# A recommendation tower on one core: two lookups by TensorE replaced with gathers by GpSimd, and the last reads shared differently

## The diff under test

In rounds 2 and 4 (counted from 0) the last of the ten on-chip tables is not looked up. GpSimd gathers its rows with two more indirect DMAs after the round's second chunk, TensorE transposes them after lookup 4 of the round, and ScalarE copies them into `vecs`; these rounds then alternate lookups and turns. All ids are still loaded in wide form for VectorE. The last round's reads of the first part were eight by SyncE and seven by GpSimd, and are now four by SyncE and eleven by GpSimd; those of the second part were eight by SyncE and seven by ScalarE, and are now five by each of SyncE, ScalarE and GpSimd, the last of these being the reads of tile 2. The waits are numbered anew to match (left out below where nothing else changes).

```diff
+GATHERED_IN = (2, 4)
...
+        EXTRA = X - 1
+
+        def looked_up_here(i, x):
+            return x != EXTRA or i not in GATHERED_IN
+
+        lookups = [(i, x) for i in range(PAIRS) for x in range(X) if looked_up_here(i, x)]
+
+        def number_of(i, x):
+            return lookups.index((i, x))
+
+        def number_before(i, x):
+
+            n = number_of(i, x) - 1
+            while n >= 0 and lookups[n][1] % 2 != x % 2:
+                n -= 1
+            return n if n >= 0 else None
...
+        FIRST_BY_SP = 4
+        LATE_BY_POOL = [(k, b) for k, b in last_reads if k == KT - 2]
+        LATE = [(k, b) for k, b in last_reads if k < KT - 2]
...
-                for k, b in last_reads[0::2]:
+                for k, b in LATE[0::2] if part else last_reads[0:FIRST_BY_SP]:
...
+                if i in GATHERED_IN and n == 1:
+                    k = GATHERED_IN.index(i)
+                    if k:
+                        pool.wait_ge(extra_turned, k)
+                    for h in range(TILES):
+                        nc.gpsimd.indirect_dma_start(
+                            out=extra_rows[:, h, :], out_offset=None, in_=table[ON_CHIP[EXTRA]],
+                            in_offset=bass.IndirectOffsetOnAxis(
+                                ap=ids_sb[:, i * TILES + h, ON_CHIP[EXTRA]:ON_CHIP[EXTRA] + 1], axis=0),
+                        ).then_inc(extra_landed, DMA)
...
-            for k, b in last_reads[1::2]:
+            for k, b in last_reads[FIRST_BY_SP:]:
                 to, source = last_diagonals(0)[b]
                 pool.dma_start(to, source).then_inc(last_by_pool_landed, DMA)
+            pool.wait_ge(last_written[1], DMA)
+            for k, b in LATE_BY_POOL:
+                to, source = last_diagonals(1)[b]
+                pool.dma_start(to, source).then_inc(late_by_pool_landed, DMA)
...
+            def turn_extra(i):
+                act.wait_ge(extra_turned, GATHERED_IN.index(i) + 1)
+                copy(vecs[:, :, G + 1 + EXTRA], turn_ps[:, 0:TILES].rearrange("d h s -> d (h s)")).then_inc(extra_moved, 1)
...
-            for k, b in last_reads[1::2]:
+            for k, b in LATE[1::2]:
                 to, source = last_diagonals(1)[b]
                 act.dma_start(to, source).then_inc(last_dots_landed[k], DMA)
-            act.wait_ge(last_by_pool_landed, len(last_reads[1::2]) * DMA)
+            act.wait_ge(last_by_pool_landed, len(last_reads[FIRST_BY_SP:]) * DMA)
             for k in range(KT - 1):
-                by_pool = sum(k == tile for tile, _ in last_reads[1::2])
-                act.wait_ge(last_dots_landed[k], (2 * TILE_DMAS - by_pool) * DMA)
+                by_others = sum(k == tile for tile, _ in last_reads[0:FIRST_BY_SP] + LATE)
+                if by_others:
+                    act.wait_ge(last_dots_landed[k], by_others * DMA)
+                if k == KT - 2:
+                    act.wait_ge(late_by_pool_landed, TILE_DMAS * DMA)
                 copy(dots_hi[:, k], dots[:, k]).then_inc(last_hi, 1)
...
-                        build_onehot(i, x)
+                        if looked_up_here(i, x):
+                            build_onehot(i, x)
...
+                if t == 1 and i in GATHERED_IN:
+                    pe.wait_ge(extra_moved, GATHERED_IN.index(i) + 1)
...
+            def turn_extra(i):
+                pe.wait_ge(turned_moved, i * ROW_CHUNKS + 1)
+                pe.wait_ge(extra_landed, (GATHERED_IN.index(i) + 1) * TILES * DMA)
+                for h in range(TILES):
+                    last = nc.tensor.transpose(turn_ps[:, h, :], extra_rows[:, h, :], ident[:])
+                last.then_inc(extra_turned, 1)
...
                 look_up(i, 4)
+                if i in GATHERED_IN:
+                    turn_extra(i)
                 look_up(i, 5)
                 turn(i, 1)
                 if i >= 2:
                     layer3(i - 2)
-                look_up(i, 6)
-                look_up(i, 7)
-                turn(i, 2)
-                look_up(i, 8)
-                turn(i, 3)
-                look_up(i, 9)
-                turn(i, 4)
+                if i in GATHERED_IN:
+                    for x in range(6, EXTRA):
+                        look_up(i, x)
+                        turn(i, x - 4)
+                else:
+                    look_up(i, 6)
+                    look_up(i, 7)
+                    turn(i, 2)
+                    look_up(i, 8)
+                    turn(i, 3)
+                    look_up(i, 9)
+                    turn(i, 4)
```

More of the change, by code:

```diff
@@ L73, in dlrm_tower @@
         rows = sb("rows", [P, ROW_BUFFERS, CHUNK, D])
+        extra_rows = sb("extra_rows", [P, TILES, D])
         ids_wide = sb("ids_wide", [P, IDS_BUFFERS, IDS_BATCH, NS], int32)
@@ L102, in dlrm_tower, with lookups_until @@
         ident = sb("ident", [P, P])
+        EXTRA = X - 1
[9 more added lines that the diff above has]
+            return n if n >= 0 else None
+        def lookups_until(i, x):
+            return sum(at <= (i, x) for at in lookups)
         look_ps = [ps(f"look_ps{b}", [P, NS]) for b in range(2)]
@@ L144, in dlrm_tower @@
         looked_moved = sem("looked_moved")
+        extra_landed = sem("extra_landed")
+        extra_turned = sem("extra_turned")
+        extra_moved = sem("extra_moved")
         turned = sem("turned")
@@ L164, in dlrm_tower @@
         last_by_pool_landed = sem("last_by_pool_landed")
+        late_by_pool_landed = sem("late_by_pool_landed")
         last_dots_landed = [sem(f"last_dots_landed{k}") for k in range(KT - 1)]
@@ L233, in load_ids_wide @@
                 if w >= IDS_BUFFERS:
-                    sp.wait_ge(onehot_ready, (w - IDS_BUFFERS + 1) * IDS_BATCH)
+                    sp.wait_ge(onehot_ready, lookups_until((w - IDS_BUFFERS) // BATCHES,
+                                                            ((w - IDS_BUFFERS) % BATCHES + 1) * IDS_BATCH - 1))
                 sp.dma_start(ids_wide[:, w % IDS_BUFFERS],
@@ L360, in place @@
             def place(i, x):
-                act.wait_ge(looked_up, i * X + x + 1)
+                act.wait_ge(looked_up, number_of(i, x) + 1)
                 if x == 0 and i:
@@ L407, in _ @@
                         prepare_table(x + 2)
-                    place(i, x)
+                    if looked_up_here(i, x):
+                        place(i, x)
                     if x == 1:
@@ L418, in _ @@
                             read_dots(i - 1)
+                    elif x == 4 and i in GATHERED_IN:
+                        turn_extra(i)
                     elif x == 5:
                         turn(i, 1)
-                    elif x == 6 and i:
-                        split(i - 1)
+                    elif x == 6:
+                        if i:
+                            split(i - 1)
+                        if i in GATHERED_IN:
+                            turn(i, 2)
                     elif x >= 7:
-                        turn(i, x - 5)
+                        if i not in GATHERED_IN:
+                            turn(i, x - 5)
+                        elif x < EXTRA:
+                            turn(i, x - 4)
                 turn(i, 5)
@@ L466, in build_onehot @@
             def build_onehot(i, x):
-                n = i * X + x
-                w = n // IDS_BATCH
+                before = number_before(i, x)
+                w = (i * X + x) // IDS_BATCH
                 if x % IDS_BATCH == 0:
                     dve.wait_ge(ids_wide_landed[w % IDS_BUFFERS], (w // IDS_BUFFERS + 1) * DMA)
-                if n >= ONEHOTS:
-                    dve.wait_ge(looked_up, n - ONEHOTS + 1)
+                if before is not None:
+                    dve.wait_ge(looked_up, before + 1)
                 nc.vector.tensor_tensor(
@@ L606, in look_up @@
             def look_up(i, x, part_of=(0, M)):
-                n = i * X + x
+                n, before = number_of(i, x), number_before(i, x)
                 if part_of[0] == 0:
@@ L611, in look_up @@
                     pe.wait_ge(onehot_ready, n + 1)
-                    if n >= 2:
-                        pe.wait_ge(looked_moved, n - 1)
+                    if before is not None:
+                        pe.wait_ge(looked_moved, before + 1)
                 for m in range(*part_of):
@@ L632, in gram @@
                 if u == 0 and half == 0:
-                    pe.wait_ge(looked_moved, (i + 1) * X)
+                    pe.wait_ge(looked_moved, lookups_until(i, X - 1))
+                    if i in GATHERED_IN:
+                        pe.wait_ge(extra_moved, GATHERED_IN.index(i) + 1)
                     pe.wait_ge(dense_placed, i + 1)
@@ L770, in last_layer2 @@
                             product.then_inc(ready, 1)
-            pe.wait_ge(looked_moved, PAIRS * X)
+            pe.wait_ge(looked_moved, len(lookups))
             last_layer2(LAST - 1, onehot_space[:, 0], layer2_ready)
```

## What the kernel has to compute

```python
e = jnp.stack([tbl_0[ids[:, 0]], ..., tbl_25[ids[:, 25]]], axis=1)
sd = jnp.einsum('bfd,bd->bf', e, dense)
ss = jnp.einsum('bfd,bgd->bfg', e, e)
z = jnp.concatenate([dense, sd, ss[:, iu, ju], dense], axis=1)   # iu, ju: upper triangle, k=1
h = jnp.maximum(z @ W_top1 + b_top1, 0.0)
h = jnp.maximum(h @ W_top2 + b_top2, 0.0)
y = h @ W_top3
```

## Where the time went without the edit

| quantity | value |
|---|---|
| time, median of 3 runs | 370.87 us (369.51 to 373.51) |
| the profiled execution's time | 370.75 us |
| its span in the trace | 368.9 us |
| TensorE (PE) busy | 327.1 us (89%) |
| VectorE (DVE) busy | 242.1 us (66%) |
| ScalarE (ACT) busy | 167.4 us (45%) |
| GpSimd (POOL) busy | 259.4 us (70%) |
| chain that ended last, by engine | PE 72%, POOL 10%, DVE 5%, issue 5%, DMA 3% |
| GpSimd's plain reads dots<-bounce, 13.0 KB, issue to landing | 2.2 us |

### One profiled run, no edit

The page is one execution under the profiler, slowest core; times in us unless marked ns, Lnnn a source line. Parts: engine busy times, 40 slices in busy tenths (PEclk is TensorE's granted clock), DMA queues, the critical chain, the costliest instruction groups (busy, mean ns, idle before and its releaser), DMA issues.

```text
span 368.9 us, 13744 instructions
## 1 busy us (share of the span) xinstructions
PE 327.1 (89%) x6256; PEld 307.4 (83%) x6256; DVE 242.1 (66%) x195; ACT 167.4 (45%) x217; POOL 259.4 (70%) x270
## 2 busy tenths in 40 slices
PE   0766769789989999999999999999999999999885
PEld 0665658678989998999999988998899988998775
DVE  2959963799158953898189915896189917781332
ACT  2347554266414752456335741465335651476111
POOL 6788877777777777777777777777777777773400
PEclk9989996999999999999999999999999999999999
DMA  6998972474427642566447742876257733631320
GB/s 154 248 242 195 309 154 60 160 142 97 101 60 199 126 116 66 151 150 127 80 144 147 119 97 60 200 120 115 76 151 151 122 83 113 163 52 32 101 39 0
DMA packets 39796, 46.33 MB, mean 126 GB/s; under 512 B 20607, under 2 KB 32602, under 8 KB 39740
## 3 DMA queue, kind: packets, MB, share of 16 engines
q1 hardware_dynamic: 25188, 27.29, 31.2%
q0 software_dynamic: 8416, 16.88, 20.1%
q10 hardware_dynamic: 6136, 1.30, 1.8%
HBM read 38.36 MB, written 7.09 MB: 123 GB/s over the span
## 4 chain that ended last, share of the span: by engine, by line
PE 72%; POOL 10%; DVE 5%; issue 5%; DMA 3%; SPq 1%; ACTq 1%; ACT 1%; POOLq 0%; DVEq 0%
PE look_ps L616 35%; PE gram_ps L643 12%; PE mlp_ps L662 11%; POOL rows L328 10%; PE turn_ps L627 7%; PE mlp_ps L676 5%; DVE onehot L473 4%; DMA bounce<-products 2%; DMA rows<-in_tbl,ids_sb 1%; SPq L308 1%; ACTq L444 1%; DVE w_lo L533 1%; PE look_ps L759 1%; ACT vecs L354 1%; PE mlp_ps L683 0%
## 5 line engine op out<-in xcount | busy, mean ns | idle before, releaser
L328 POOL DMA_INDIRECT rows<-in_tbl,ids_sb x256 | 254.5, 994 | 79.6 <-issue 77.2
L473 DVE TENSOR_TENSOR onehot<-ids_wide,row_ps 125x2048 fp32r<-125x2048 int32 x80 | 180.3, 2282 | 28.7 <-PE look_ps L616 27.0
L616 PE MATMUL look_ps<-onehot,table_hi 125*128 125x256 f32 x640 | 167.4, 298 | 26.4 <-DVE onehot L473 15.4
L616 PE MATMUL look_ps<-onehot,table_lo 125*128 125x256 f32 x640 | 160.5, 287 | 0.0
L616 PEld LDWEIGHTS look_ps<-onehot,table_hi 125*128 125x128 f32 x640 | 125.1, 195 | 32.0 <-issue 24.7
L616 PEld LDWEIGHTS look_ps<-onehot,table_lo 125*128 125x128 f32 x640 | 125.6, 196 | 0.0
L354 ACT ACTIVATE vecs<-look_ps 128x256 f32<-128x256 f32 x80 | 54.1, 702 | 110.5 <-PE look_ps L616 50.4
L354 ACT ACTIVATE vecs<-turn_ps 128x512 f32<-128x512 f32 x64 | 81.0, 1265 | 40.4 <-PE turn_ps L627 40.4
L486 DVE COPY products<-gram_ps 128x432 f32<-128x432 f32 x32 | 19.4, 605 | 73.1 <-PE gram_ps L643 68.0
L643 PEld LDWEIGHTS gram_ps<-vecs 128*27 128x27 f32 x4096 | 44.0, 105 | 17.0 <-issue 9.4
L643 PE MATMUL gram_ps<-vecs 128*27 128x27 f32 x4096 | 53.0, 193 | 5.5 <-issue 5.0
(11 more groups left out here) (70 smaller groups left out, 172.7 us busy)
## 6 DMA issues: line engine op xcount, KB each, us to landing
ids_wide<-in_ids_t SPq DMA_DIRECT2D x40, 256.0 KB
bounce<-products SPq DMA_DIRECT2D x7, 864.0 KB, 4.2
rows<-in_tbl,ids_sb POOLq DMA_INDIRECT x256
rows<-in_tbl SPq DMA_DIRECT2D x6, 448.0 KB
products<-in_tbl SPq DMA_DIRECT2D x4, 448.0 KB
dots<-bounce SPq DMA_DIRECT2D x42, 26.0 KB
dots<-bounce ACTq DMA_DIRECT2D x42, 26.0 KB
dots<-in_dense_t SPq DMA_DIRECT2D x8, 128.0 KB
```

What stands on the lines that cost most here:

```text
L328: nc.gpsimd.indirect_dma_start(out=rows[:, buffer, at, :], out_offset=None, in_=table[f], in_offset=bass.IndirectOffsetOnAxis(ap=ids_sb[:, ...
L473: nc.vector.tensor_tensor(onehot[:, x % ONEHOTS], ids_wide[0:TP, w % IDS_BUFFERS, x % IDS_BATCH, :].unsqueeze(1).to_broadcast([TP, M, NS]) ...
L616: last = nc.tensor.matmul(look_ps[x % 2][:], part[:, x, m, :], onehot[:, x % ONEHOTS, m, :], start=(m == 0 and part is table_hi), stop=(m ...
```

## A guess before measuring

GpSimd's unbroken issue of gathers was taken to bound the last turn, with TensorE nearly level: 370.9 + 3.0 for the later last turn - 0.7 for the tail's reads = 373.2 us, range 369.5 to 376.0 us.

## Timing with the edit

The edit cost 0.77% of the run time.

The changed kernel takes 372.85 us (median of 32 runs, 369.45 to 377.43) against 369.69 us (32 runs, 366.96 to 374.30) for the kernel before: a ratio of 1.0077, 95% interval 1.0056 to 1.0098. It is slower by about 2.8 us by this ratio. All ratios here leave out executions that took over 1.5% more than the fastest of the same kernel, so the plain medians differ by a little more, 3.2 us.

What follows compares the result with a forecast made beforehand.

Steps and rivals of the forecast that it cites:

- GpSimd's queue of gathers sets the last turn: End of the gathers: four more, 5.2 us, start the last gather at about 340.0 and the last turn 3.0 us later.
- some 6 us at the end: Before the last turn: TensorE, ready by about 336.2, waits for rows until the turn can start at about 342.4.
- all the work behind it moves by as much: After the last turn of gathered rows: everything that follows moves by +3.0 us.
- the time stays within 1% on the slow side: Whole kernel: 373.2 us, no change within 1%, slightly slower; chance 0.68 for within 1%.
- the sum: Whole kernel: 370.9 + 3.0 for the later last turn - 0.7 for the tail = 373.2 us.
- TensorE saves 3.2 us: Rounds 2 and 4: two lookups leave TensorE, 3.8 us, and two pairs of transposes come, about 0.3 us each.
- ready by about 336.2: Before the last turn: with 3.2 us less work, TensorE is ready by about 336.2 and waits for rows.
- the faster end: Whole kernel: if gathers had room, TensorE's 3.2 us and the tail's 0.7 us give 367.0 us; faster by over 1%, 0.10.
- the new sharing of the last reads gives 0.7 us: Tail: SyncE's four reads no longer make the second write late, GpSimd issues eleven plus five; counted as -0.7 us.
- late landings of 4 us and GpSimd's tail reads: End and tail: slow landings and sixteen queued reads giving nothing back, +4.8 us, 375.7 us; slower by over 1%, 0.22.

## Review

### Why the prediction was right, and where it was not

The main cause of the loss: GpSimd was already issuing gathers without a break, 256 of them at 0.94 us plus 0.30 us, and had only about 2.2 us of slack at the end (4.65 us from its last gather's start to the last turn, less 2.44 us of landing). Four more gathers take 5.0 us. Added alone to the kernel before, with every lookup kept, they made it take 1.0124 times as long (1.0060 to 1.0187), and the stretch from round 1's last turn to round 7's went from 239.6 to 242.65 us; in the whole change it is 242.55 us. With eight more gathers alone the ratio was 1.0192 (1.0120 to 1.0264). With all else of the changed rounds but the gathers held at 256, it was 1.0001 (0.9961 to 1.0042).

- That GpSimd's queue of gathers sets the last turn: right in the changed kernel. The last gather was forecast at about 340.0 and the last turn at about 342.4, +3.0 us; in the trace they start at 339.94 and 342.50, +3.09 us, with 2.44 us of landing where 2.2 us was put in from plain reads. (340.0 and 2.2 make 342.2; the forecast's other 0.2 us has no source, and the true landing happens to fill it.) It holds less sharply elsewhere: with the changed rounds and the last reads as before, the last turn came 3.44 us after the last gather and waited for ScalarE's copy. And TensorE did not wait some 6 us at the end, as forecast, but 1.03 us; it had waited 3.4 us for rows in all between 100 and 349 us, 2.07 us of it in round 4, behind a landing of 4.60 us.
- That all the work behind it moves by as much, and that the time stays within 1% on the slow side: right by the times. 373.2 us was forecast, 372.85 us measured; against the 369.69 us of the kernel before over as many runs the rise is 2.8 us, where the sum had 2.3 us. That the totals agree to 0.4 us is partly luck: the sum started from 370.9 us, a median of three runs that lies 1.2 us over that of 32, and its rise was too small. The profiled execution doesn't show the tail moved as a whole; from the last turn to the last result it took 27.19 us against 25.96 us before, partly at a lower TensorE clock.
- That TensorE saves 3.2 us and would be "ready by about 336.2": this step failed. It counted matmuls and not the single buffer (`turn_ps`) that TensorE's turns fill and ScalarE's copies empty. In the changed kernel TensorE waited 3.2 us in rounds 2 and 4 before turns for that buffer (0.50, 0.79, 1.42 and 0.48 us), where the kernel before has no such wait: all that was to be saved. With the two lookups gone but the number of gathers held at 256, nothing was gained (1.0001); there the same waits were 2.7 us, and 0.7 us went to a wait for rows behind a landing of 5.94 us. In round 4 of the changed kernel the last turn would have come at 220.64 without its wait for rows, against 219.90 before. In round 2 it would have come at 139.9, 0.4 us earlier than before, not 1.6 us. It did not hurt the forecast because GpSimd's lateness stood above it. But the faster end, 367.0 us "if gathers had room after all", counted on it: with the gathers held at 256, TensorE's share of that was not there.
- That the new sharing of the last reads gives 0.7 us: not borne out. Alone it measured 1.0028 (0.9994 to 1.0063), which leaves no room for 0.7 us. The second write did go out at once (in the changed kernel 0.03 us after the products were moved, at 351.85, against 0.97 us before). But in that trace the products themselves were late, after a wait of 1.12 us in the Gram matmuls, so the write came 9.35 us after the last turn against 9.32 us before. The trace with the last reads alone has a tail 1.1 us shorter; why the times don't show it stays open. With the last reads put back in the changed kernel the ratio was 1.0148 (1.0089 to 1.0207) against 1.0077 with them, so a gain there isn't excluded either.
- That late landings of 4 us and GpSimd's tail reads would bring 375.7 us: the last gather landed in 2.44 us, so this did not happen at the end. Landings over 4 us did occur earlier, 4.57 us in round 2 and 4.60 us in round 4; they changed where TensorE waited, not when GpSimd's last gather started.

### What to carry to other kernels

Before work is moved to an engine, take its rate over the whole kernel and its slack at the last consumer, not its busy share. GpSimd looked 70% busy here, but each gather is followed by 0.30 us that no wait explains, so it had no more than 2.2 us to give. A slow landing uses up slack as well: here one gather landed in 2.4 us and another of the same execution in 4.6 us. On the giving side, a matmul group taken out is only worth its time if what follows it on TensorE has its buffer free: with a single buffer between transposes and ScalarE's copies, the lookup between two turns was also the time in which the copy was made. A wait called "issue" ahead of an instruction that reuses a buffer is worth a look at that buffer's reader.

### What the runs showed of the hardware

Waits on TensorE of about 2 us were in several places followed by a lower granted clock, so they can cost more than their length. The changed kernel's windows after its wait of 2.07 us for rows, during its tail's wait of 1.89 us, and after that:

```profile
222.70:226.70 4.00, 3.99 (x119) 3.47 (x121) 0.61 (x1) 1.61 (x2) 2.83 (x3) 0.57 0.21 53
355.00:358.70 3.70, 1.88 (x16) 1.67 (x15) 0.00 (x0) 0.40 (x1) 2.84 (x5) 1.00 0.34 49
359.90:363.20 3.30, 3.30 (x18) 3.30 (x17) 1.57 (x4) 0.40 (x2) 0.00 (x0) 0.52 0.00 0
```

In the last of them the clock is near its lower level, 1.2 of 2.4 GHz. The chain of the changed kernel there, with the last tile's matmuls at full clock below:

```profile
360.99 0.85 PE mlp_ps L864 x4
361.84 0.85 PE gram_ps L864 x4
...
363.40 0.46 PE mlp_ps L864 x4
...
364.76 0.36 PE turn_ps L883 x4
```

Four matmuls take 0.85 us at the lower level and 0.46 us at the full one. The twelve of the third tile took 2.41 us (360.99 to 363.40), those of the last tile 1.36 us (363.40 to 364.76), so the lower clock cost 1.05 us there. The Trainium skill ("TensorE: Matmul & The Clock Gate", section "What's actually happening") has two such states, 1.2 GHz when idle and 2.4 GHz when busy; the 0.52 of this window agrees with the lower one. The kernel with the changed rounds and the last reads as before had a tail wait of 3.1 us that ended at 356.2, a granted clock of 0.69 over the 11 us from 355 us on, and the longest tail of all, 28.1 us. A lower clock does not follow every such wait: the kernel with two lookups less and no small turns waited 2.7 us in its tail and went on at full clock, and so did the kernel before after 1.67 us. And in round 4 of the changed kernel no later cost is seen: from its last turn to that of round 5 it took 41.06 us, the kernel before 41.64 us. So a trace's tail alone does not size a change of 1 us.
